# All loops of a transformer layer written out, and the product with the values one step later behind the scores

## The diff under test

`over_chunks` and `over_units` no longer make hardware loops: every engine's stream has all 16 chunks and all 16 units behind each other, and all semaphore targets and addresses are constants. `PV_BEHIND` goes from 2 to 3. The values of step s then stand in step s + 3, and what counts from `PV_BEHIND` comes one step later: the copy of `ps_acc`, the sums and stores, the inversion, the next unit's loads. Items, rows, masks and exponentials keep their steps. The last unit ends with three values products instead of two.

```diff
-PV_BEHIND = 2
+PV_BEHIND = 3
...
     total = BATCH * NCH
-    for n in (0, 1):
-        body(n, 0, n, total)
-    with eng.Fori(1, total // 2 - 1) as i:
-        for u in range(2):
-            body(2 * i + u, i, u, total)
-    for n in (total - 2, total - 1):
+    for n in range(total):
         body(n, n // 2, n % 2, total - 1 - n)
...
         def over_units(eng, body):
-            body(0, 0, True, False)
-            with eng.Fori(0, (UNITS - 2) // 2) as i:
-                body(2 * i + 1, 1, False, False)
-                body(2 * i + 2, 0, False, False)
-            body(UNITS - 1, 1, False, True)
+            for n in range(UNITS):
+                body(n, n % 2, n == 0, n == UNITS - 1)
```

## What the kernel has to compute

```python
def _L0_attn_ref(x, W_attn, b_attn, W_proj, b_proj):
    qkv = x @ W_attn + b_attn
    q, k, v = jnp.split(qkv, 3, axis=2)
    ...
    scores = jnp.einsum('bhqd,bhkd->bhqk', qh, kh) * scale
    scores = jnp.where(causal, scores, -jnp.inf)
    probs = jax.nn.softmax(scores, axis=-1)
    out = jnp.einsum('bhqk,bhkd->bhqd', probs, vh)
    ...
    return out @ W_proj + b_proj

x = x + _L0_attn_ref(_layernorm(x, axis=-1), ...)
x = x + _L0_ffn_ref(_layernorm(x, axis=-1), ...)
```

## Where the time went without the edit

| | us |
|---|---|
| median of three runs | 2332.3 |
| lowest and highest | 2324.53, 2335.58 |
| the profiled execution's own time | 2325.41 |
| its span, first to last instruction | 2323.3 |
| PE, DVE, ACT, POOL busy | 2116.0, 1847.2, 1446.2, 469.9 |

### One profiled run, no edit

One profiled execution on the slowest core, in us unless ns is written; L12 is line 12 of the kernel. 1 busy time (PEld: TensorE's weight loads), 2 busy tenths in 40 slices (PEclk: granted clock), 3 DMA queues, 4 the chain that ended last, 5 costly groups with the idle time before them and its releaser, 6 DMA issues. The chain is left out here.

```text
span 2323.3 us, 49864 instructions
## 1 busy us (share of the span) xinstructions
PE 2116.0 (91%) x15605; PEld 1235.1 (53%) x15605; DVE 1847.2 (80%) x2413; ACT 1446.2 (62%) x2768; POOL 469.9 (20%) x621
## 2 busy tenths in 40 slices
PE   4995899999999999999999999999999488888888
PEld 2884454444544444444444444444443277777777
DVE  7994888887888788788788878868883177777776
ACT  1332178786787678678688767868878334444443
POOL 0000001010010111101111011110110256655554
PEclk8998599998999899899899989979999689999999
DMA  2998322211222112121121211212110312222220
GB/s 88 343 371 300 49 56 63 67 52 46 67 57 67 47 51 73 51 67 47 50 72 52 67 47 51 73 47 71 46 51 20 81 42 73 72 72 72 72 72 28
DMA packets 163045, 185.32 MB, mean 80 GB/s; under 512 B 41936, under 2 KB 102880, under 8 KB 160736
## 3 DMA queue, kind: packets, MB, share of 16 engines
q1 hardware_dynamic: 154112, 174.50, 24.9%
q10 hardware_dynamic: 8672, 7.60, 1.1%
HBM read 104.16 MB, written 76.02 MB: 78 GB/s over the span
## 5 line engine op out<-in xcount | busy, mean ns | idle before, releaser
L856 ACT ACTIVATE probs<-ps_s 128x512 f32<-128x512 f32 x2176 | 1148.5, 602 | 338.1 <-PE ps_s L969 325.3
L879 DVE TENSOR_REDUCE maxes<-ps_m 128x2 f32<-128x1024 f32 (+1 forms) x960 | 1135.7, 1218 | 221.5 <-PE ps_m L934 164.6
L969 PE MATMUL ps_s<-qs,ks 50*128 50x512 f32 (+3 forms) x2560 | 825.4, 423 | 20.3 <-issue 11.5
L934 PE MATMUL ps_m<-ks,qs 48*128 48x512 f32 (+3 forms) x2560 | 740.1, 437 | 38.5 <-DMA ks<-ones 25.0
L969 PEld LDWEIGHTS ps_s<-qs,ks 50*128 50x128 f32 x2560 | 416.4, 194 | 510.3 <-ACT probs L856 445.2
L988 PE MATMUL ps_acc<-probs,vs 128*32 128x512 f32 (+3 forms) x5120 | 614.2, 562 | 10.2 <-ACT acc_sb L839 7.1
L934 PEld LDWEIGHTS ps_m<-ks,qs 48*128 48x128 f32 x2560 | 372.0, 195 | 144.7 <-DVE maxes L879 57.9
L794 POOL TENSOR_SCALAR_AFFINE_SELECT probs<-probs 128x512 f32<-128x512 f32 x256 | 158.3, 637 | 802.5 <-ACT probs L856 802.4
L1127 POOL TENSOR_TENSOR hid<-square,hid 128x512 fp32r<-128x512 f32 x128 | 195.4, 1547 | 189.1 <-DVE square L1152 183.6
L940 PE MATMUL ps_m<-mask_half,ident_half 64*128 64x128 bf16 x2048 | 211.7, 227 | 0.0
L988 PEld LDWEIGHTS ps_acc<-probs,vs 128*32 128x32 f32 x5120 | 110.8, 111 | 180.4 <-issue 97.1
(11 more groups left out here) (126 smaller groups left out, 1592.4 us busy)
## 6 DMA issues: line engine op xcount, KB each, us to landing
qs<-q_scr SPq DMA_DIRECT2D x384, 64.0 KB, 2.5
ks<-k_scr SPq DMA_DIRECT2D x384, 64.0 KB, 2.6
q_scr<-parts SPq DMA_DIRECT2D x32, 512.0 KB, 4.1
k_scr<-parts SPq DMA_DIRECT2D x32, 512.0 KB, 5.4
v_scr<-v_out SPq DMA_DIRECT2D x16, 1024.0 KB, 7.1
vs<-v_scr SPq DMA_DIRECT2D x16, 1024.0 KB, 6.0
o_scr<-acc_sb SPq DMA_DIRECT2D x64, 256.0 KB, 2.8
o_in<-o_scr SPq DMA_DIRECT2D x32, 256.0 KB
```

What stands on the lines that cost most here:

```text
L856: act.activation(probs[:, s % RING, x], ps_s[:, k % BANKS], ACT.Exp).then_inc(ring_taken, 1)
L879: last = dve.tensor_reduce(maxes[c % 2][:, :, pairs, tt, i], banks, AX.X, ALU.max)
L934: last = pe.matmul(ps_m[:, 2 * slot + r, col:col + width], qs[par][rows, c, p, tt * P:(tt + 1) * P], ks[par][rows, i, p, 0:width], start=T ...
L969: last = pe.matmul(ps_s[:, k % BANKS, at:at + width], ks[u][rows, j // TT, p, j % TT * P:(j % TT + 1) * P], qs[u][rows, c, p, q0:q0 + widt ...
```

## Forecast, written ahead of the run

The prediction saw PE's stops at attention's six taken branches, the clock falling behind them, and a ring of short waits inside units as the bound. 2325.4 - 58.6 (edges) - 9 (later values) = 2257.8, so 2258 us, range 2240 to 2284.

## Timing with the edit

Faster: a run takes 2.9% less time than it did.

The changed kernel takes 2263.8 us (median of four runs, 2259.1 to 2279.6); the kernel before, timed beside it, takes 2333.9. The ratio is 0.9709, with a 95% interval of 0.9644 to 0.9775. The forecast was 2258 us. The profiled execution took 2259.07 us, with a span of 2257.1 us.

The account below looks back on a forecast made before the run.

Parts of the forecast that it names:

- The loop's edges: Attention's six taken branches, with PE's stop and the clock's fall, hold 58.6 us, 9.8 each; writing out removes them.
- The values one step later: At a unit's first chunk border, s2 no longer waits for ACT's copy: 0.6 us saved, fifteen times, 9 us.
- the same at the other chunk borders, sum 0: Moving the short values product at the other chunk borders lengthens one step by 0.43 us and shortens the next equally.
- The quarter us that the upper bound gives to DVE: In the long chunks, DVE evens out by 0.25 us as the short values product changes places; counted only in the bound.
- Register work and the outer stages: Computed targets in attention's loop and the short loops of the outer stages cost nothing on the path: 0 us each.
- What moves along: Copy, inversion, stores and loads come later at no cost, 0 us; chunk 2's loads keep about 0.8 us to spare.
- The ends: Unit 0 loses a values product and the last unit gains one, about 1 us, hidden: 0, bounds -1 and +1.
- Loads late, or the copy's wait only moves: Rival in attention: SP's loads come late or s3 waits for the copy, up to 0.5 us lost a unit; 2274 us, chance 0.17.
- The place, not the branch: Rival in attention: the stall comes every second unit regardless of the branch, so writing out leaves it; 2316 us, chance 0.04.
- Code for the feed-forward stage: Rival: the written-out feed-forward stage needs about 18 more instruction packets, each stalling PE like an edge; 2434 us, chance 0.02.

Follow-up runs that it names:

- e4: Kernel before with the outer stages written out and attention's loop at four units a turn (two taken branches, not six), values two behind: 2276.8 us, ratio 0.9740.
- d2: Changed kernel with values two behind, plus two pauses of PE (80 and 50 satisfied waits) at the start of six units: 2338.5 us in one execution.
- e2: Kernel before with all loops kept, only the values moved to three steps behind: 2290.6 us, ratio 0.9806.
- e1: Changed kernel with all loops written out, but the values kept two steps behind: 2273.5 us, ratio 0.9727.
- e6: Changed kernel with the loads of the next unit's queries and keys issued two steps sooner: 2263.2 us, ratio 0.9703.
- e3: Changed kernel with the loops of the stage ahead of attention and the feed-forward stage kept, attention written out: 2279.6 us, ratio 0.9733.
- d3: Changed kernel, values three behind, plus two pauses of PE (80 and 50 satisfied waits) at the start of six units: 2276.8 us in one execution.
- p3: Changed kernel, values three behind, with single pauses of PE (20 to 240 satisfied waits) ahead of six units: pauses hold 39 us over units 2 to 13.
- p2: Changed kernel with values two behind and single pauses of PE (20 to 240 satisfied waits) ahead of six units: pauses hold 38 us over units 2 to 13.
- e5: Changed kernel with score products that nobody reads added in the last unit from s16 on: 2250.8 us, ratio 0.9642.

## Review

### Why the prediction was right, point by point

**The loop's edges** (58.6 us): right in size, and for the reason given, PE's stop at the branch and the clock that falls behind it. e4 ties the stop to the branch, and d2 brings back 61.1 us with pauses alone. The working's weak point was to treat 9.8 us as the price of an edge whatever stands behind it. With the values three behind an edge holds 5.9 (e2).

**The values one step later** (9 us, fifteen times 0.6): right with the loops gone. Between e1 and the changed kernel, which differ in this alone, a plain unit goes from 92.51 us (740.10 / 8) to 91.88, or 9.5 us over fifteen. Against the kernel before it is 0.47 a unit, since written-out units with values two behind are 0.1 us longer (next point). The copy's wait is worth 0.70 in chunk 0 (7.49 us before, 6.79 after). The weak step is "the same at the other chunk borders, sum 0": chunks 1 and 2 each got 0.12 to 0.13 us longer (16.67 to 16.79, 28.95 to 29.08), and e2, with the loops kept, has 29.13 in chunk 2. The quarter us that the upper bound gives to DVE was the author's estimate and shows in no run: the gain is those 9.5 us, where the bound has 14.5.

The greater miss is of another kind: the two terms do not add. By the medians the loops alone are worth some 64 us (e1), the values alone some 45 (e2), and both together 70. The term that was mis-sized for a kernel with loops is the values': there they also take some 23 us out of the edges. With the loops gone, what is left for them is those 9.5 us, and the falls at s2 that e1 shows. The sum came out because the loop's term was read from the kernel before, whose edges have the values two behind, and the values' term was priced in a plain unit.

**Register work and the outer stages** (0): right within 2 us for the register work. The earlier trace rows begin at s10 and could not show chunk 0: in e4, with values two behind, it takes 7.50 us in the loop's plain units and 7.60 in unit 14, written out behind the loop. So writing out cost 0.1 us a unit there; why is open. The outer stages: ahead of attention all kernels lie between 280.1 and 282.7 us, and behind it between 496.6 and 506.4, with the loops kept (506.4, 503.3 and 498.4) or not.

**What moves along** (0, with 0.8 us to spare for the loads of chunk 2): the price was right, the margin wrong. The working took PE's first use, 1115.91, as the time when the loads are wanted; the wait for them stands ahead of it and was passed at 1114.96, so the margin before was 1.5 us and not 2.5. Now nothing is to spare: PE's wait ends with the landing. e6 shows that it costs nothing, because ACT's exponential ends last there.

**The ends** (0, within 1 us): wrong by 5.5 us for the last unit. The forecast took its 88.6 us as given, while they are most likely the luck of one execution; neither part of the change is needed for a longer one (e1 has 94.7 with two behind, e2 103.9 with the loops). The 6.1 us behind attention, on the other side, lie within the range of that part over all kernels. That the two nearly cancel is luck, and without it the total would lie some 6 us off.

**The rivals.** *Loads late, or the copy's wait only moves*: the loads were late as it said, at no price, and the copy ends 0.11 us before it is wanted. *The place, not the branch*: refuted by e4. *Code for the feed-forward stage*: refuted. Written out, the outer stages take 16 packets more on q8 (123 against 107 in e3), where the working counted 18 for the feed-forward stage alone (behind attention 18 in all, against 7 in e3, where none starts between 1917.6 and 2230.2 us), and they cost no time that shows: the chunks stand 29.0 us apart. The whole program takes fewer packets than before, 123 against 132. The stage now runs so (window, beside the earlier trace rows):

```profile
1762.00:2257.00 495.00, 398.70 (x2324) 347.13 (x2312) 365.25 (x577) 193.28 (x338) 280.83 (x224) 0.92 0.24 69
```

The traces show what the branch costs: 3.5 us of branch with the loop, and 1102.50 us of twelve units at clock 1.00 without it. In each of the fourteen taken branches of attention (six before, six in e2, two in e4) a packet of 16 KB starts on q8 0.3 to 1.6 us behind the branch's start, and the branch ends behind it; around the one of before that falls through, none starts from 5 us ahead to 3.7 behind. Such packets come in the straight code of the changed kernel too, 85 in units 1 to 14, but there PE's weight loads never idle for more than 0.84 us.

### What to carry to other kernels

A taken branch at the end of a long loop body (3.5 us here, 0.2 in the short loops) cost 9.8 us an edge before and 5.9 in e2, where PE is the engine that must not stop: count the stop, the second stop close behind it and the time at half clock, and read the last from windows at the period of the loop. Two edits that remove stops near each other are not to be added up, since the price of one stop hangs on the next (the same pauses held 61.1 us in d2 and 31.4 in d3); price the second in a kernel that already has the first. Where a stage runs out of side work at its end, look there for a fallen clock in more than one execution.

### What the runs showed of the hardware

Three things were not expected. A pause of PE of 2.7 us with no branch and no wait for a transfer was enough for the granted clock to go to 0.50, the lower of the two levels that the traces show, for 3.4 to 13.7 us; one of 0.5 us left it at 1.00 (p3, p2). At a wait of 0.9 us at a chunk border the clock fell now and then, twice in e1, once in p2 and not in the plain units of e4, so equal code gives unequal units.

In the last unit, which forms no maxima, PE was busy 69.93 of 75.00 us where another unit has 91.62 of 91.90, and there the clock fell, well ahead of its end, in nine of eleven executions, once in each, and stayed at 0.50 to the end of the unit. Products that nobody reads kept it up in three of three, and the kernel with them took 2250.8 us (e5) where e6, without them, took 2263.2 in the same session. The runs with filling lie within 4 to 7 us of each other; without it the changed kernel's four lie within 20.6, but e6's within 6, so that the filling narrows the scatter is not shown.
